# Attention loop: values and denominators one step behind their scores, nope rows staged once and spread by transfers, one buffer for both rough keys

## What was changed

- The denominators of both branches are computed together, one step later (`denominators(x - 1)`), and so are the values (`weigh(x - 1, j)`); value buffers go from 4 and 2 to 4 and 4, and `o2` is doubled.
- The nope parts of key 1 and query go to one PSUM bank, those of the window key beside a score, and ScalarE copies them to one buffer, `nope`, with two instructions. Twelve transfers a step spread them into the heads' rows of `qt`, `k1` and `kw`.
- The two rough keys share the buffer `kb`, so that one rough product covers both branches.
- The output projection uses the bank of `dn`; gates and expert slots are read in place.
- The order on every engine is rewritten, and the last results drain in two further rounds of the loop.

```diff
-        kwb = sb("kwb", [D, HG, T], BF16)
-        k1b = sb("k1b", [D, HG, T], BF16)
+        kb = sb("kb", [D, HG, 2, T], BF16)
+        nope = sb("nope", [P, 3, T])
...
 SyncE
+                def spread_kq(x):
+                    sp.wait_ge(s["kqn_copied"], x + 1)
+                    for i in range(HG):
+                        sp.dma_start(qt[x % 2][ROPE:D, i, :], nope[i * NOPE:(i + 1) * NOPE, 1, :]).then_inc(s["qn_in"], 16)
+                    for i in range(HG):
+                        sp.dma_start(k1[x % 2][ROPE:D, i, :], nope[i * NOPE:(i + 1) * NOPE, 0, :]).then_inc(s["kn_in"], 16)
+                def spread_kw(x):
+                    sp.wait_ge(s["kwn_copied"], x + 1)
+                    for i in range(HG):
+                        sp.dma_start(kw[x % 2][ROPE:D, i, :], nope[i * NOPE:(i + 1) * NOPE, 2, :]).then_inc(s["kwn_in"], 16)
+                def run(x):
...
+                    spread_kq(m)
...
+                    sp.wait_ge(s["vbd_ready"], x + 1)
+                    load_sel(m)
+                    spread_kw(m)
...
 TensorE
-                def k_nope(b, g):
-                    nc.tensor.matmul(sc[:, 1, 0:T], wlk[:, g * P:(g + 1) * P], lat[:, :], start=True, stop=True).then_inc(s["kn_ps"], 1)
+                def kq_nope(x):
+                    g = x % G
+                    nc.tensor.matmul(sc[:, 1, 0:T], wlk[:, g * P:(g + 1) * P], lat[:, :], start=True, stop=True)
+                    plain(sc[:, 1, T:2 * T], 0, nt, g).then_inc(s["kqn_ps"], 1)
+                def kw_nope(x, bank, at):
+                    plain(sc[:, bank, at:at + T], 2, xt, x % G).then_inc(s["kwn_ps"], 1)
...
                     def late(i, bank):
-                        nc.tensor.matmul(bank[:, 0:T], qb[:, i, P:T], k1b[:, i, :], start=True, stop=True)
-                        return nc.tensor.matmul(bank[:, T:2 * T], qb[:, i, P:T], kwb[:, i, :], start=True, stop=True)
+                        return nc.tensor.matmul(bank, qb[:, i, P:T], kb[:, i, :, :], start=True, stop=True)
...
+                def denominators(x):
+                    par = x % 2
+                    pe.wait_ge(s["masked"], (x + 1) * HG)
+                    if x:
+                        pe.wait_ge(s["log13"], x)
...
+                    for kt in range(NT):
+                        for i in range(HG):
+                            right = prob[par][:, i, :, 0:T] if kt == 0 else prob[par][:, i, :, T:TQ]
+                            last = nc.tensor.matmul(dn[i * VH:(i + 1) * VH, :, kt * P:T], cst("ones"), right, start=(kt == 0), stop=(kt == NT - 1))
+                    last.then_inc(s["dn_ps"], 1)
...
+                def run(x):
+                    n, m, p = x + 1, x + 2, x - 1
+                    q_transposes(n); kw_transposes(n)
+                    scores(x, 0, 0); scores(x, 0, 1); q_project(m, 0); scores(x, 1, 0)
+                    rough(n, 0); q_project(m, 1); scores(x, 1, 1); rough(n, 1); scores(x, 2, 0)
+                    out_project(done, x); scores(x, 2, 1); rough(n, 2); rough(n, 3)
+                    scores(x, 3, 0); kw_project(m, 0); scores(x, 3, 1); rough(n, 4)
+                    denominators(p); selected_scores(x); kq_nope(m); rough(n, 5)
+                    kw_project(m, 1); rough(n, 6); kw_nope(m, 0, T)
+                    weigh_selected(x); weigh(p, 0); max_transposes(n); weigh(p, 1)
...
 ScalarE
-                def latent_rows(b, g):
-                    act.wait_ge(s["kn_ps"], step(b, g) + 1)
-                    for i in range(HG):
-                        nc.scalar.copy(k1[g % 2][ROPE:D, i, :], sc[i * NOPE:(i + 1) * NOPE, 1, 0:T]).then_inc(s["kn_copied"], 1)
+                def kq_nope_out(x):
...
+                    nc.scalar.copy(nope[:, 0:2, :].rearrange("p j c -> p (j c)"), sc[:, 1, :]).then_inc(s["kqn_copied"], 1)
+                def kw_nope_out(x, bank, at):
...
+                    nc.scalar.copy(nope[:, 2, :], sc[:, bank, at:at + T]).then_inc(s["kwn_copied"], 1)
...
+                def run(x):
+                    max_row(x, 0); max_row(x, 1); transposed(n, "trq_ps", "qt_ready", qt, 0); exp(x, 0, 0)
+                    transposed(n, "trk_ps", "kt_ready", kw, 1); max_row(x, 2); exp(x, 0, 1); exp(x, 1, 0)
+                    max_row(x, 3); q_copy(m, 0); exp(x, 1, 1); exp(x, 2, 0); q_copy(m, 1)
+                    exp(x, 2, 1); exp(x, 3, 0); exp(x, 3, 1); k_copy(m, 0); reciprocals13(p)
+                    exp_selected(x); kq_nope_out(m); kw_nope_out(m, 0, T); k_copy(m, 1); reciprocal2(x)
...
 VectorE
-                def q_plain_rows(b, g):
-                    dve.wait_ge(s["qn_ps"], step(b, g) + 1)
-                    for i in range(HG):
-                        nc.vector.tensor_copy(qt[g % 2][ROPE:D, i, :], pj[i * NOPE:(i + 1) * NOPE, 1, 0:T]).then_inc(s["qn_rows"], 1)
-                def kw_plain_rows(b, g):
-                    dve.wait_ge(s["kwn_ps"], step(b, g) + 1)
-                    for i in range(HG):
-                        nc.vector.tensor_copy(kw[g % 2][ROPE:D, i, :], pj[i * NOPE:(i + 1) * NOPE, 1, 0:T]).then_inc(s["kn_rows"], 1)
+                def run(x):
+                    normalise2(x - 1); normalise13(x - 2)
+                    selected_cast(n); q_cast(n); latent_cast(n); rotate_q(m, 0); kw_cast(n); maxima(n, 0)
+                    rotate_q(m, 1); maxima(n, 1); finish(done); maxima(n, 2); maxima(n, 3); rotate_k(m, 0)
+                    maxima(n, 4); maxima(n, 5); rotate_k(m, 1); maxima(n, 6); rope_rows(m)
```

More of the change, by code:

```diff
@@ L1150, in attend @@
         rden = sb("rden", [P, 3, T])
-        o1, o3, o2, o13 = (sb(n, [P, T]) for n in ("o1", "o3", "o2", "o13"))
+        o1, o3, o13 = (sb(n, [P, T]) for n in ("o1", "o3", "o13"))
+        o2 = [sb(f"o2{i}", [P, T]) for i in range(2)]
         att = sb("att", [P, G, T])
@@ L1175, in attend, with live, sequence_ends @@
         res_v = res_d.rearrange("(b t p) c -> b p t c", t=NT, p=P)
[L1176 to L1184, removed]
+        def live(x):
+            return 0 <= x < S
+        def sequence_ends(x):
+            b, g = divmod(x, G)
+            return b - 1 if g == 1 and b >= 1 else None
         spread = {"start": (0, 1), "q": (2,), "k": (3, 4), "qt": (5, 6, 7), "kt": (8, 9), "next q": (10, 11),
@@ L1219, in load_sel @@
                         sp.dma_start(vc[par][i * KEEP:(i + 1) * KEEP, :], vs_d[b][:, at:at + VH]).then_inc(vc_in[par], 16)
[L1221 to L1248, removed]
@@ L1276, in _ @@
                     sp.wait_ge(sk_out[n], 16 * NS * G // RING)
[L1277 to L1280, removed]
+                load_sel(1)
+                for x in range(S + 2):
+                    run(x)
                 sp.wait_ge(s["out_done"], 16 * B)
@@ L1315, in kw_project @@
                         pe.wait_ge(s["xt_in"], 16 * (b + 1))
[L1316 to L1322, removed]
+                    pe.wait_ge(s["rq"], (x * NT + t + 1) * 2)
+                    pe.wait_ge(s["q_copied"], x * NT + t + 1)
@@ L1324, in transposes @@
                     for i in range(HG // 2):
                         for t in range(NT):
-                            last = nc.tensor.transpose(pj[:, 0, i * T + t * P:i * T + (t + 1) * P],
+                            last = nc.tensor.transpose(pj[:, bank, i * T + t * P:i * T + (t + 1) * P],
                                                        tok[x][:, t, 2 * i:2 * i + 2, :].rearrange("p i c -> p (i c)"), ident)
                     return last
[L1330 to L1359, removed]
-                        pe.wait_ge(s["kwb_ready"], st + 1)
+                def q_transposes(x):
+                    pe.wait_ge(s["q_add"], (x + 1) * NT)
+                    pe.wait_ge(s["rk"], (x * NT + 1) * 2)
+                    pe.wait_ge(s["k_copied"], x * NT + 1)
+                    transposes("q", 0).then_inc(s["trq_ps"], 1)
@@ L1433, in weigh @@
                     for kt in range(NT):
                         for i in range(HG):
-                            if kt == 0 and j == 0 and not what:
-                                pe.wait_ge(s["masked"], st * 4 + i + 1)
-                            left = v[:, kt, i * VH:(i + 1) * VH] if what else cst("ones")
-                            dst = (av if what else dn)[i * VH:(i + 1) * VH, j, kt * P:T]
+                            right = prob[par][:, i, :, 0:T] if kt == 0 else prob[par][:, i, :, T:TQ]
@@ new lines, in run @@
+                def run(x):
+                    n, m, p = x + 1, x + 2, x - 1
+                    now, prep, ahead, behind = live(x), live(n), live(m), live(p)
+                    done = sequence_ends(x)
+                    if prep:
+                        q_transposes(n)
+                        kw_transposes(n)
+                    if now:
+                        scores(x, 0, 0)
+                        scores(x, 0, 1)
+                    if ahead:
+                        q_project(m, 0)
+                    if now:
+                        scores(x, 1, 0)
+                    if prep:
+                        rough(n, 0)
```

(224 more changed lines are left out.)

631 lines of the change are left out of this document (295 added, 336 removed).

## The program it belongs to

```python
q  = concat(nq @ w_dq_nope, rope(nq @ w_dq_rope))            # 16 heads x 96
k1 = concat(ckv @ w_dk_nope, rope(x @ w_krope) / 16)         # branch 1, rope part common to all heads
ks, vs = rows of x with the 32 highest scores, projected     # branch 2
kw, vw = x @ w_wink, x @ w_winv                              # branch 3
a1 = attn(q, k1, v1, causal=True)
a2 = attn(q, ks, vs, causal=False)
a3 = attn(q, kw, vw, causal=True)
out = (g0 * a1 + g1 * a2 + g2 * a3) @ w_proj
x = x + out + experts(xn)
```

## Baseline

| | |
|---|---|
| median of 3 runs | 1447.81 us (1447.5 to 1449.07) |
| the profiled execution: its time, its span | 1449.11 us, 1447.0 us |
| busy share of the span: PE, DVE, ACT, POOL | 91%, 81%, 63%, 54% |
| busy in the loop, 700 to 1060 us: PE, DVE, ACT, POOL | 345.9, 315.6, 236.8, 219.0 us of 360 |
| granted TensorE clock in the loop | 1.00 |
| chain that ended last: PE, DVE, ACT, issue | 32%, 29%, 12%, 8% |
| selected keys (48 KB), issue to landing | 1.9 us |
| exact exponential (`prob`), selected exponential | 0.48 us, 0.38 us |
| cast of a rough window key (`kwb`) | 0.81 us |

### Its profile

The page is one execution under the profiler, slowest core; times in us unless marked ns, Lnnn a source line. Parts: engine busy times, 40 slices in busy tenths (PEclk is TensorE's granted clock), DMA queues, the critical chain, the costliest instruction groups (busy, mean ns, idle before and its releaser), DMA issues.

```text
span 1447.0 us, 36856 instructions
## 1 busy us (share of the span) xinstructions
PE 1324.0 (91%) x12036; PEld 1043.2 (72%) x12036; DVE 1166.6 (81%) x4254; ACT 912.6 (63%) x2429; POOL 784.1 (54%) x1209
## 2 busy tenths in 40 slices
PE   5877899779999999999999999999999999999997
PEld 4665778547777777777777777777777777777775
DVE  5875645478989898989898888888888888888883
ACT  6874346456666666666666666666666666666664
POOL 3774003135656565666666555556565656565563
PEclk9888999899999999999999999999999999999999
DMA  9564222241010101010101010101010101001000
GB/s 258 170 184 135 59 76 83 76 112 34 15 46 6 46 5 47 6 47 5 46 7 44 9 43 9 43 9 42 13 39 17 37 23 28 27 25 28 24 20 5
DMA packets 108315, 70.38 MB, mean 49 GB/s; under 512 B 31488, under 2 KB 99072, under 8 KB 108128
## 3 DMA queue, kind: packets, MB, share of 16 engines
q1 hardware_dynamic: 104032, 59.62, 14.9%
q0 software_dynamic: 4096, 8.40, 2.0%
HBM read 39.92 MB, written 27.66 MB: 47 GB/s over the span
## 4 chain that ended last, share of the span: by engine, by line
PE 32%; DVE 29%; ACT 12%; issue 8%; SPq 0%; POOL 0%; DVEq 0%; DMA 0%; POOLq 0%; ACTq 0%
DVE junk L1771 7%; PE av L1440 6%; ACT qt L1613 6%; DVE qt L1733 6%; DVE kw L1738 6%; PE pj L1287 6%; PE dn L1440 4%; PE sc L1413 3%; DVE qb L1728 2%; PE mx L1456 2%; ACT vw L1573 2%; ACT rden L1596 2%; PE mx L1399 2%; DVE o L1808 2%; PE sc L1414 1%
## 5 line engine op out<-in xcount | busy, mean ns | idle before, releaser
L1933 POOL TENSOR_SCALAR_AFFINE_SELECT prob<-prob 128x256 f32<-128x256 f32 x512 | 229.4, 472 | 369.6 <-ACT prob L1618 369.6
L1771 DVE CUSTOM_DVE_ANT_0 junk<-mx,const 128x128 bf16<-128x128 f32 (+1 forms) x1024 | 303.2, 352 | 14.8 <-PE mx L1364 14.6
L1618 ACT ACTIVATE prob<-sc 128x384 f32<-128x384 f32 x512 | 235.2, 485 | 104.5 <-PE sc L1414 101.1
L1613 ACT COPY qt<-mx 32x256 f32<-32x256 f32 x256 | 92.8, 363 | 184.5 <-PE mx L1399 179.8
L1413 PE MATMUL sc<-qt,k 128*128 128x256 f32 x512 | 163.1, 400 | 21.1 <-ACT prob L1618 19.5
L1413 PE MATMUL sc<-qt,kw 128*128 128x256 f32 x512 | 156.7, 388 | 0.0
L1925 POOL TENSOR_TENSOR tok_k<-rcos_k,rsin_k 128x256 f32<-128x256 f32 x128 | 118.2, 945 | 40.7 <-DVE rsin_k L1714 40.7
L1733 DVE COPY qt<-pj 32x256 f32<-32x256 f32 x256 | 107.9, 421 | 13.9 <-PE pj L1293 6.0
L1738 DVE COPY kw<-pj 32x256 f32<-32x256 f32 x256 | 107.9, 422 | 8.0
L1440 PE MATMUL dn<-prob,const 128*32 128x256 f32 (+1 forms) x2048 | 111.1, 332 | 0.3 <-POOL prob L1933 0.3
L1413 PEld LDWEIGHTS sc<-qt,k 128*128 128x128 f32 x512 | 82.2, 190 | 35.9 <-issue 32.6
(11 more groups left out here) (255 smaller groups left out, 3522.0 us busy)
## 6 DMA issues: line engine op xcount, KB each, us to landing
xin<-xs_d SPq DMA_DIRECT2D x71, 64.0 KB, 1.8
ys_d<-ty SPq DMA_DIRECT2D x71, 64.0 KB, 1.7
xt_d<-xhl SPq DMA_DIRECT2D x16, 256.0 KB, 2.9
nt_d<-nhl SPq DMA_DIRECT2D x16, 256.0 KB
a_nt<-nt_d SPq DMA_DIRECT2D x16, 256.0 KB, 2.7
a_nk<-nt_d SPq DMA_DIRECT2D x16, 256.0 KB, 2.6
a_xt<-xt_d SPq DMA_DIRECT2D x16, 256.0 KB, 2.7
vc<-vs_d SPq DMA_DIRECT2D x256, 4.0 KB
```

The source lines that it names most:

```text
L1613: nc.scalar.copy(qt[g % 2][D:P, i, :], mx[0][i * 32:(i + 1) * 32, 0:T]).then_inc(s["mrow"], 1)
L1618: nc.scalar.activation(prob[g % 2][:, i, j, :], sc[:, j, 0:TQ], ACT.Exp, scale=SCALE).then_inc(s["exp_done"], 1)
L1771: nc.vector.tensor_tensor_reduce(out=junk[:, n, 0:width], in0=bank[:, at:at + width], in1=cst("mask")[:, T - width:T], scale=1.0, scalar=- ...
L1933: ins = nc.gpsimd.affine_select(out=at[j], in_=at[j], compare_op=ALU.is_ge, fill=0.0, base=0, pattern=[[0, 2], [1, P]], channel_multiplier=-1)
```

## Measured

Slower: a run takes 24.6% more time than it did.

The changed kernel takes 1807.65 us (median; 1801.12 to 1809.71), the kernel before 1448.44 us on the same chips: a ratio of 1.246, 95% interval 1.240 to 1.251. That is 359 us slower, 5.6 us in each of 64 steps. The first stage did not change: in its 290 us TensorE is busy 233.0 us, before 229.7 us. So the loss lies in the attention loop; the profiled execution's span is 1805.3 us, against 1447.0 us. Two of the kernels further on had runs that were two or three per cent longer at a lower mean clock; their times are the medians of their other runs.

The account below looks back on a forecast made before the run. TensorE was the nominal bound, about 16.5 us a step, but the transfer round of 17.7 us was to set the step: 0.4 us over today's, some 27 us over 64 steps, giving 1475 us, range 1395 to 1540.

Parts of the forecast that it names:

- The change's nominal gain: Attention loop: eight 0.42 us row copies a step leave VectorE, 3.4 of its 15.0 us, but not on the limiting round.
- The round of staging copy, issues, landing, cast and TensorE: Attention loop: reciprocals through staging copy 2.2 us, issues 8, landing 1.6, cast 0.8, TensorE 5.1; 17.7 us a step.
- TensorE's stretch: Attention loop: from the first rough product with the window key to the end of the denominators, 5.1 us.
- Seventeen issues: Transfer queue, each step: twelve extra transfers make seventeen issues, 0.45 to 0.5 us each, about 8 us.
- today's step: Attention loop before the change: 17.26 us between loads of selected keys; the new round was put 0.4 us above it.
- Lagged values and denominators: Attention loop: no longer waiting for their own step's masks or reciprocals, they could let TensorE close up about 1 us a step.
- The strongest other side: Transfer queue: at 0.35 us an issue, round about 15.7 us, TensorE sets 16.4, kernel near 1393 us; chance of faster 0.42.

## Review

### Why the prediction had the sign and missed the size

The main cause: twelve small transfers a step, issued one after another on one queue at 0.6 us or more each, with five loads between them, close a round that every step has to wait for. With three of these transfers in place of twelve (three of four heads then keep old rows) the kernel took 1538 us; with all twelve, but the five loads ahead of them, 1699 us; with a quarter of their bytes still 1800 us. So 269 of the 359 us follow the number of transfers, and the bytes have no part in it. That share holds the wait of the loads too, which then stand behind two transfers in place of eight: with no transfers at all, but the loads still held back until engines had copied the rows, the kernel took 1624 us. With no transfers, the row copies shared between VectorE and ScalarE, all maxima rows copied first and the loads freed, it took 1512 us: 295 us are gone there. The times with fewer transfers and with fewer bytes are of one run each; the changed kernel's own four runs lie within 9 us.

- *The change's nominal gain, VectorE's 3.4 us a step, is not on the path.* Right. VectorE's busy time fell from about 15.3 to 11.7 us a step (315.6 of 360 us at 17.5 us a step, 180.9 of 360 us at 23.4 us), and the kernel became slower.
- *The round of staging copy, issues, landing, cast and TensorE sets the step.* The mechanism was right. The sum made it 17.7 us; in a step from 1036.64 to 1059.67 us it is 23.0 us: 11.0 us of issues, 1.4 us until VectorE starts the cast, 0.8 us until the first rough product, 7.7 us to the end of the denominators, and 2.1 us of reciprocals, selected exponential and staging copy. Two terms were mis-sized, the issues and TensorE's stretch.
- *Seventeen issues take about 8 us, at 0.45 to 0.5 us each.* They took 9.9 to 11.0 us, 10.3 us at the median of 32 steps. The twelve go from one on-chip buffer to another and cost 0.60 to 0.62 us each when undisturbed, four in 2.41 or 2.50 us. The price came from loads out of DRAM, and both readings behind it were thin. The three loads of 32 rows of 1 KB in 2.43 us were an exception: in 9 of 11 such bursts from 600 to 1400 us of the kernel before they took 1.35 us, 0.45 us each, and in the changed kernel they take 1.36 us. The row of the right kind stood at the end of the first stage of the kernel before, where six transfers of 32 rows go from one on-chip buffer to another, at 0.59 to 0.68 us each; the first, of 64 KB, reads `271.66 0.59 SPq L1262 DMA_DIRECT2D a_wlk<-wn  x1`. With 0.04 us to the next issue, twelve of these and five at 0.45 us make an estimate of 9.8 us, and a round of about 19.5 us.
- *TensorE needs 5.1 us from the first rough product to the end of the denominators.* It took 7.7 us. With its waits filled by useless matmuls the clock stayed at 1.00 and the stretch took 5.6 us, so about 0.5 us was missing at full clock: the joint denominators take 1.43 us, and I had entered one branch, 0.79 us in the kernel before. The other 2.1 us are the clock, which was 0.50 in the 4 us after the first rough product. I had no term for it. The Trainium skill, "TensorE: Matmul & The Clock Gate", section "HAM oscillation — how this bites in real kernels", says that waits for transferred data can put TensorE at half rate again and again. The trace agrees: from 700 to 1420 us the granted clock is 0.50 once in each step, mostly for about 7 us. It is not the wait for the window key by itself that brings it down, for the clock fell 0.2 us into that wait, and in two other steps before it; in these three steps an earlier wait of TensorE, of 1.8 to 2.8 us, for the query's cast or the latents, goes before. The whole kernel only fell to 1761 us with both waits filled, in one run, so the clock adds to the loss and is not its root.
- *The loads of selected keys and latents are not affected.* I did not write this down, which was the omission: the round had no term for them. The queue issues in order, so these loads now wait for copies or transfers in front. VectorE waited 3.4 us a step for the selected keys (105.1 us in 31 steps). In kernels without transfers, freeing only these loads took 1586 us down to 1512 us. The step that takes over the next sequence's latents is also slower: from one load of selected keys to the next, four steps in a row are 26.7, 21.4, 23.1 and 22.2 us long.
- *The round is 0.4 us over today's step.* That step, 17.26 us, was one of a group of four, of which one takes 18.4 us; the mean is 17.5 us. The sum's own margin was thus 0.2 us a step, far less than the errors of its terms. The kernel became slower by the mechanism that was forecast, but a sum with that margin did not earn the sign: in that part it was luck.
- *Lagged values and denominators let TensorE close up by about 1 us a step.* Not seen. With transfers gone and loads free the kernel is still 64 us, 1.0 us a step, above the kernel before (ratio 1.045), at a granted clock of 1.00 in the loop. Part of what stands there may be the place that I gave VectorE's eight copies, 3.6 us between its last maxima and the next casts; this was not tried elsewhere, so the run does not price the new order by itself. What the lag, the joint denominators and the common rough key are worth in a good order stays open; none was tried alone.
- *The strongest other side, issues at 0.35 us and 1393 us.* Only lone loads from DRAM went that fast: selected keys at 0.30 us, a sequence's 256 KB of rows at 0.34 us. Behind the transfers of the changed kernel the selected keys took 0.42 to 0.59 us.

The Trainium skill, "DMA: Bandwidth & Descriptors", section "Issuing engines are not separate DMA queues", says that the time a sequencer spends initiating a transfer is usually small beside the transfer. Here one issue is 0.62 us against 1.9 us to landing, a third, and seventeen in a row are 10 to 11 us against that same 1.9 us; the measurement decides. Issuing from a second engine was not tried.

### What to carry to other kernels

Before engine copies are replaced by transfers, count the issues that stand in a row on the queue between the producer and the last consumer, price them by transfers of the same kind, from on-chip buffer to on-chip buffer here, wherever in the kernel these stand, and by several of them, and close the round with landing and the work behind it. A load that shares the queue inherits every wait ahead of it: moving five loads ahead of twelve transfers was worth 109 us. Compare the round with the mean step and not with one. Where such a round leaves TensorE waiting, look at its granted clock from the first of the waits on, and add that too.

### What the runs showed of the hardware

On this queue an issue of a 32-row transfer from one on-chip buffer to another took the same 0.62 us with 32 KB as with 8 KB (four in 2.50 us in both). Loads from DRAM with 32 rows of 1 KB took 0.45 us each (three in 1.36 us), behind the same transfers; whether source or destination makes the difference was not tried. In 17 of 60 groups of four in the changed kernel the first or second four took longer, 2.8 to 3.6 us, for no reason that was found. The granted clock was 0.50 for about 7 us in a step with two waits of TensorE, 2.06 and 2.62 us, with 1.6 us of work between them, and it fell at the start of the second.
